# Rotary attention's slot order changed, and the second expert layer computed with its output transposed

**Profiler page.** The page is one execution under the profiler, slowest core; times in us unless marked ns, Lnnn a source line. Parts: engine busy times, 40 slices in busy tenths (PEclk is TensorE's granted clock), DMA queues, the critical chain, the costliest instruction groups (busy, mean ns, idle before and its releaser), DMA issues. The chain is left out here.

```text
span 1558.0 us, 23573 instructions
## 1 busy us (share of the span) xinstructions
PE 1328.2 (85%) x8284; PEld 1044.3 (67%) x8284; DVE 931.6 (60%) x1833; ACT 683.5 (44%) x1548; POOL 680.1 (44%) x586
## 2 busy tenths in 40 slices
PE   5799738888888887885889848979999999999898
PEld 5799733443443443444879847758898989899777
DVE  6455567767557556535885857646555555555465
ACT  2354314544445444422425314346555555555553
POOL 5556444865765755436524444454111111111153
PEclk9999957999999999995879978989999999999999
DMA  7454130000000000005435130021000000000101
GB/s 273 149 170 141 39 74 1 0 1 1 0 1 1 1 1 1 1 2 191 160 99 179 44 103 25 1 75 61 1 2 1 1 2 1 1 1 1 65 15 41
DMA packets 51274, 75.12 MB, mean 48 GB/s; under 512 B 4032, under 2 KB 42080, under 8 KB 51168
## 3 DMA queue, kind: packets, MB, share of 16 engines
q1 hardware_dynamic: 48096, 65.30, 12.7%
q0 software_dynamic: 3072, 8.39, 1.7%
HBM read 57.17 MB, written 16.52 MB: 47 GB/s over the span
## 5 line engine op out<-in xcount | busy, mean ns | idle before, releaser
L832 POOL TENSOR_TENSOR gqa_PS<-gqa_PT 128x512 f32<-128x512 f32 x128 | 161.0, 1279 | 165.4 <-ACT gqa_PT L899 87.8
L937 DVE TENSOR_REDUCE gqa_M<-gqa_A_ps 128x2 f32<-128x1024 f32 x126 | 153.2, 1216 | 100.1 <-PE gqa_A_ps L1085 99.9
L899 ACT ACTIVATE gqa_PT<-gqa_ring 128x512 f32<-128x512 f32 x256 | 138.9, 595 | 150.7 <-PE gqa_ring L1093 150.7
L1322 POOL TENSOR_TENSOR win_E<-win_E,win_inverse 128x512 f32<-128x512 f32 x64 | 66.6, 1041 | 303.8 <-DVE win_inverse L1445 303.8
L1360 ACT ACTIVATE win_E<-win_S_ps,win_negmax 128x128 f32<-128x128 f32 x256 | 90.7, 366 | 129.9 <-DVE win_negmax L1441 129.9
L1104 PE MATMUL gqa_V_ps<-gqa_PT,gqa_V 128*64 128x512 f32 x512 | 126.6, 615 | 17.7 <-DVE gqa_sumT L947 12.6
L284 POOL TENSOR_TENSOR moe_wi_l<-moe_wi_raw,moe_wi_h 128x2048 fp32r<-128x2048 f32 x16 | 73.9, 4618 | 134.4 <-ACT moe_wi_h L318 134.4
L540 PE MATMUL moe_bank<-moe_wo_h,moe_h_h 128*128 128x256 f32 x384 | 113.9, 297 | 18.5 <-DVE moe_h_l L447 18.4
L335 ACT ACTIVATE moe_hg<-moe_bank 128x320 f32<-128x320 f32 x128 | 56.1, 438 | 148.1 <-PE moe_bank L529 143.6
L540 PE MATMUL moe_bank<-moe_wo_l,moe_h_h 128*128 128x256 f32 x384 | 111.8, 291 | 0.0
L540 PE MATMUL moe_bank<-moe_wo_h,moe_h_l 128*128 128x256 f32 x384 | 111.7, 291 | 0.0
(11 more groups left out here) (279 smaller groups left out, 3934.5 us busy)
## 6 DMA issues: line engine op xcount, KB each, us to landing
moe_wi_raw<-in_L_ffn_wi SPq DMA_DIRECT2D x16, 1024.0 KB, 5.1
moe_wo_raw<-in_L_ffn_wo SPq DMA_DIRECT2D x16, 1024.0 KB, 8.2
moe_xg<-slots SPq DMA_DIRECT2D x16, 256.0 KB, 7.6
expert_rows<-moe_ys SPq DMA_DIRECT2D x16, 256.0 KB, 2.2
slots<-moe_h_l SPq DMA_DIRECT2D x5, 512.0 KB, 9.6
all_X<-in_L_attn_x SPq DMA_DIRECT2D x4, 512.0 KB, 5.9
win_raw<-in_L_attn_Wo SPq DMA_DIRECT2D x8, 256.0 KB, 2.8
win_raw<-in_L_attn_Wq SPq DMA_DIRECT2D x6, 256.0 KB, 2.8
```

Source lines behind the costliest of these rows:

```text
L832: nc.gpsimd.tensor_tensor(PS[:, i, f, :], PT[:, f, 2 * i, :], PT[:, f, 2 * i + 1, :], ALU.add).then_inc(s["add"], 1)
L899: nc.scalar.activation(PT[:, f, k, :], ring[:, bank_of("S", g, k, f), :], ACT.Exp, scale=SCALE).then_inc(s["ex"], 1)
L937: nc.vector.tensor_reduce(M[:, j, p, :], first_scores(g, j)[:, :, 0:L], AX.X, ALU.max).then_inc(s["mx"], 1)
L1322: nc.gpsimd.tensor_tensor(E[:, t % 2, :, :], E[:, t % 2, :, :], inverse[:, t % 2, :].unsqueeze(2).to_broadcast([P, BLK * PAIRS, KEYS]), AL ...
```

**Old kernel.**

- measured: 1551.03, 1555.67, 1561.24 us, median 1555.67
- profiled execution: 1559.77 us, its span 1558.0 us
- busy: PE 1328.2 us (85%), DVE 931.6 (60%), ACT 683.5 (44%), POOL 680.1 (44%)
- mean granted clock: 0.94 of full
- first expert phase: 0 to about 190 us
- rotary attention: about 190 to 700 us; PE busy 356.7 of the 420 us from 280 to 700
- second expert phase: about 700 to 906 us

**Task.**

```python
def _L0_ffn_ref(inputs, gate_weight, wi, wo):            # E=8 experts, C=320 slots each
    gate = (tokens @ gate_weight.T).astype(jnp.float32)
    probs = softmax(gate); top1_idx = argmax(gate)
    ...                                                   # rank in the expert, kept if rank < C
    dispatch_data = jnp.einsum('tec,th->ech', sec_mask_f, tokens)
    h = jnp.einsum('ech,ehi->eci', dispatch_data, wi)     # 256 -> 1024
    h = jax.nn.gelu(h, approximate=False)
    expert_out = jnp.einsum('eci,eih->ech', h, wo)        # 1024 -> 256
    ans = jnp.einsum('tec,ech->th', combine_weights, expert_out)

def _L0_attn_ref(x, W_attn, W_out, b_out):               # 16 heads of 16, 4 kv heads, values of 64
    qkv = x @ W_attn
    q, k = _apply_rope(q, sin, cos), _apply_rope(k, sin, cos)
    scores = jnp.einsum('bkgqd,bkld->bkgql', qg, k) / D_K ** 0.5
    probs = softmax(scores, axis=-1)
    ctx = jnp.einsum('bkgql,bkle->bkgqe', probs, v)
    return ctx @ W_out + b_out

x = x + 0.5 * _L0_ffn_ref(_layernorm(x), ...)
x = x + _L0_attn_ref(_layernorm(x), ...)
x = x + 0.5 * _L0_ffn_ref(_layernorm(x), ...)
x = x + 0.5 * _L1_ffn_ref(_layernorm(x), ...)
x = x + _L1_attn_ref(_layernorm(x), ...)
x = x + 0.5 * _L1_ffn_ref(_layernorm(x), ...)
```

**Patch.** Expert phase: the second layer takes the output weights as stationary operand and the 320 tokens as columns (8 blocks x 2 feature tiles x 3 products), so the result is transposed. ScalarE evacuates it to yt, TensorE transposes it back (six transposes) after the second hidden block of the next expert's first layer, and VectorE copies it out. Rotary attention: the fourth scores of a pair move to the head of the next slot, the comparison products of a pair stay within one slot, the order of products is changed, and the output weights are loaded, rounded and split later, as is the bias addition.

```diff
--- before.py
+++ after.py
@@ -110,12 +110,12 @@
     CAP = int(1.25 * NTOK / E)
     CAP = max(CAP + CAP % 2, 4)
     KF = FF // P
-    TS = [0, P, CAP - P]
     LASTW = CAP - 2 * P
     HRING = 3
     QS = 4
     QT = T // QS
     ZROWS = 4
+    BACK = 2
     FILLS = E * CAP // (ZROWS * P)
 
     with ExitStack() as stack:
@@ -164,16 +164,17 @@
         hg = mem.sb("hg", [P, KF, CAP], F32)
         h_h = mem.sb("h_h", [P, KF, CAP], F32R)
         h_l = mem.sb("h_l", [P, KF, CAP], F32R)
+        yt = mem.sb("yt", [P, KD, CAP], F32)
         ys = mem.sb("ys", [P, 3, D], F32)
         ready = 0 if x_src is not None else 1
         zeros = h_l
         bank = [mem.ps(f"bank{i}", [P, 512]) for i in range(8)]
         gate_ps, rank_ps, tr_ps, gw_ps = bank[0:2], bank[4:6], bank[2:4], bank[6]
-        hp, yp, xp = bank[0:3], bank[3:6], bank[6:8]
+        hp, yp, xp = bank[0:3], bank[3:5], bank[6:8]
 
         s = {n: mem.sem(n) for n in (
             "gw_in const fill zeroed mvs rsd xn tr xev logit lm exp oh rk idx scat "
-            "t_done xs_hi xs_lo w_hi wi_lo wo_lo m1 gelu h_split m2 y_sb y_out gTs round dve pool").split()}
+            "t_done xs_hi xs_lo w_hi wi_lo wo_lo m1 gelu h_split m2 yt_sb yt_done y_sb y_out gTs round dve pool").split()}
         x_in = [mem.sem(f"x_in{q}") for q in range(QS)]
         if prepare:
 
@@ -249,7 +250,7 @@
                 sp.dma_start(y_dram[bass.ds(e * CAP, 2 * P), :].rearrange("(c p) d -> p c d", p=P),
                              ys[:, 0:2, :]).then_inc(s["y_out"], 16)
                 sp.dma_start(y_dram[bass.ds(e * CAP + 2 * P, LASTW), :],
-                             ys[P - LASTW:P, 2, :]).then_inc(s["y_out"], 16)
+                             ys[0:LASTW, 2, :]).then_inc(s["y_out"], 16)
 
             in_pairs(sp, E, expert)
             sp.wait_ge(s["y_out"], 32 * E)
@@ -336,6 +337,11 @@
                 if not (isinstance(e, int) and e == E - 1):
                     slots_hi(e + 1)
                     split_hi(e + 1, g + j, 1 - j)
+                act.wait_ge(s["m2"], e + 1)
+                wait(act, s["yt_done"], e)
+                for k in range(KD):
+                    last = nc.scalar.activation(yt[:, k, :], yp[k][:, 0:CAP], ACT.Copy)
+                last.then_inc(s["yt_sb"], 1)
 
             split_hi(0, 0, 0)
             slots_hi(0)
@@ -437,8 +443,16 @@
 
             rounds = Chain(dve, s["round"])
 
+            def results(e):
+                dve.wait_ge(s["yt_done"], e + 1)
+                wait(dve, s["y_out"], 32 * e)
+                nc.vector.tensor_copy(ys[:, 0:2, :], xp[0][:, :].rearrange("p (t d) -> p t d", d=D))
+                nc.vector.tensor_copy(ys[0:LASTW, 2, :], xp[1][0:LASTW, 0:D]).then_inc(s["y_sb"], 1)
+
             def expert(e, g, j):
                 for c in range(KF):
+                    if c == BACK and not (isinstance(e, int) and e == 0):
+                        results(e - 1)
                     n = KF * e + c
                     own.n = base + n
                     dve.wait_ge(s["gelu"], n + 1)
@@ -452,14 +466,10 @@
                     for i, (_, _, at) in enumerate(PIECES):
                         if at == e:
                             round_piece(i)
-                dve.wait_ge(s["m2"], e + 1)
-                wait(dve, s["y_out"], 32 * e)
-                for i in range(3):
-                    last = nc.vector.tensor_copy(ys[:, i, :], yp[i][:, 0:D])
-                last.then_inc(s["y_sb"], 1)
 
             slots_lo(0)
             in_pairs(dve, E, expert)
+            results(E - 1)
 
         @block.tensor
         def _(pe):
@@ -511,6 +521,7 @@
             def transpose_slots(e, g, j):
                 pe.wait_ge(xg_in[j], 32 * (g + 1))
                 wait(pe, s["xs_lo"], e)
+                wait(pe, s["y_sb"], e - 1)
                 for k in range(KD):
                     for c in range(3):
                         rows = P if c < 2 else LASTW
@@ -518,10 +529,21 @@
                                                    ident[0:rows, 0:rows])
                 last.then_inc(s["t_done"], 1)
 
+            def transpose_results(e):
+                pe.wait_ge(s["yt_sb"], e + 1)
+                for c in range(3):
+                    rows = P if c < 2 else LASTW
+                    for k in range(KD):
+                        last = nc.tensor.transpose(xp[c // 2][0:rows, (c % 2 * KD + k) * P:(c % 2 * KD + k + 1) * P],
+                                                   yt[:, k, c * P:c * P + rows], ident[:, :])
+                last.then_inc(s["yt_done"], 1)
+
             def expert(e, g, j):
                 pe.wait_ge(s["xs_lo"], e + 1)
                 pe.wait_ge(s["wi_lo"], e + 1)
                 for c in range(KF):
+                    if c == BACK and not (isinstance(e, int) and e == 0):
+                        transpose_results(e - 1)
 
                     wait(pe, s["gelu"], KF * e + c - HRING + 1 if c >= HRING else KF * e - (KF - 1 - c) % HRING)
                     steps = [(a, b, k) for a, b in ((wi_h, xs_h), (wi_h, xs_l), (wi_l, xs_h)) for k in range(KD)]
@@ -532,17 +554,18 @@
                 if not (isinstance(e, int) and e == E - 1):
                     transpose_slots(e + 1, g + j, 1 - j)
                 pe.wait_ge(s["wo_lo"], e + 1)
-                wait(pe, s["y_sb"], e)
+                wait(pe, s["yt_sb"], e)
                 for c in range(KF):
                     pe.wait_ge(s["h_split"], KF * e + c + 1)
-                    for i, t0 in enumerate(TS):
-                        for n, (a, b) in enumerate(((h_h, wo_h), (h_h, wo_l), (h_l, wo_h))):
-                            last = nc.tensor.matmul(yp[i][:, 0:D], a[:, c, t0:t0 + P], b[:, j, c, :],
+                    for k in range(KD):
+                        for n, (a, b) in enumerate(((wo_h, h_h), (wo_l, h_h), (wo_h, h_l))):
+                            last = nc.tensor.matmul(yp[k][:, 0:CAP], a[:, j, c, k * P:(k + 1) * P], b[:, c, :],
                                                     start=(c == 0 and n == 0), stop=(c == KF - 1 and n == 2))
                 last.then_inc(s["m2"], 1)
 
             transpose_slots(0, 0, 0)
             in_pairs(pe, E, expert)
+            transpose_results(E - 1)
 
 
 class Gathered:
@@ -629,12 +652,12 @@
 
 
 
+
     def slot(g):
         b, p = g // PAIRS, g % PAIRS
 
-        def ahead(step):
-            n = NT * (g + 1) + step + 1
-            return [("A", n // NT, n % NT)] if n < NT * NP else []
+        def ahead(j):
+            return [("A", g + 1, j)] if g + 1 < NP else []
 
         def turned(c, *names):
             return [("T", c, n) for n in names] if c < n_batch else []
@@ -642,38 +665,37 @@
         def rows(c, half, *tiles):
             return [("Y", c, half, j) for j in tiles] if c >= 0 else []
 
-        extra = {0: (turned(b, "K1"), [], [], []),
-                 1: ([], turned(b + 1, "F0"), turned(b + 1, "F1"), turned(b + 1, "F2")),
-                 2: (turned(b + 1, "F4"), turned(b + 1, "F3"), [], turned(b + 1, "F6")),
-                 3: (turned(b + 1, "F8"), turned(b + 1, "F5"), turned(b + 1, "F7"), turned(b + 1, "F9")),
-                 4: ([], rows(b - 1, 1, 0), [], rows(b - 1, 1, 1)),
-                 5: ([], rows(b - 1, 1, 2), [], rows(b - 1, 1, 3)),
-                 6: (turned(b + 1, "K0"), rows(b, 0, 0), [], rows(b, 0, 1)),
-                 7: ([], rows(b, 0, 2), [], rows(b, 0, 3))}[p]
+        extra = {0: (turned(b, "K1"), [], []),
+                 1: (turned(b + 1, "F0"), turned(b + 1, "F1"), turned(b + 1, "F2")),
+                 2: (turned(b + 1, "F4"), turned(b + 1, "F3"), turned(b + 1, "F6")),
+                 3: (turned(b + 1, "F8"), turned(b + 1, "F5"), turned(b + 1, "F7", "F9")),
+                 4: (rows(b - 1, 1, 0), [], rows(b - 1, 1, 1)),
+                 5: (rows(b - 1, 1, 2), [], rows(b - 1, 1, 3)),
+                 6: (rows(b, 0, 0), turned(b + 1, "K0"), rows(b, 0, 1) + turned(b + 1, "TA0")),
+                 7: (rows(b, 0, 2), [], rows(b, 0, 3))}[p]
+
+        def scored(c, k):
+            return [("S", c, k, 0), ("S", c, k, 1)] if c >= 0 else []
 
         def rows_of(step):
             if p == 0:
                 return [("I", b + 1, step)]
             return [("E", 2 * (PAIRS // 2 + g - 1) + step // 2)] if g <= PAIRS // 2 and step % 2 else []
 
-        def scored(k):
-            return [("S", g, k, 0), ("S", g, k, 1)]
-
-        steps = ([("H", g - 2)] if g > 1 else []) + ([("V", g - 1, 1)] if g else []) + ahead(0) + scored(0)
-        steps += rows_of(0) + extra[0] + ([("N", b + 1)] if p == 1 else [])
-        steps += ahead(1) + scored(1) + ([("U", g - 1)] if g else []) + extra[1]
-        steps += ([("R", g - 1)] if g else []) + rows_of(1)
         c, q = (g + 2) // PAIRS, (g + 2) % PAIRS
-        steps += ahead(2) + rows_of(2) + scored(2) + [("V", g, 0)] + turned(c, f"TA{q}") + extra[2]
-        steps += ([("C", g - 1)] if g else []) + ahead(3) + scored(3)
-        steps += rows_of(3) + extra[3]
```

(44 more changed lines are left out.)

**Effect.** Change in run time: -2.5%.

The changed kernel takes 1517.33 us (median of 1516.14 to 1519.69) against 1555.61 us before (1551.03 to 1561.24): ratio 0.9745, 95% interval 0.9716 to 0.9775. The profiled execution of the changed kernel has a span of 1514.5 us, against 1558.0.

The account below looks back on a forecast made before the run. It took in-order TensorE to pace the rotary slots through waits at full clock, and to bound the expert layers: 1555.7 - 28 (slots) - 4 (head) - 3 (experts) = about 1521 us; predicted 1522 us, range 1503 to 1548.

Parts of the forecast that it names:

- the wait of the comparison product for VectorE's row maxima: Rotary slots: second comparison product waits for VectorE's reduction, 29.4 us in all; three quarters, 22 us, taken as removed.
- its wait for the evacuation of the query transpose: Rotary slots: a slot's last comparison product waits on a transpose issued just ahead, 17.9 us; nearly all, 16 us, removed.
- gave back 10 us: Rotary slots: waits moving elsewhere; GpSimd's additions must be ready for key sums within about 5 us of slot start.
- the fear that these additions would come 2 us late in each slot: Rotary slots, strongest opposite case: GpSimd's additions release key sums and exponentials later, 64 us lost against 38 gained, 1575 us.
- The term of the slots: Rotary slots: 22 and 16 us of waits removed, 10 us given back, leaving 28 us saved.
- The prediction's 14.7 us a slot: Rotary stage, about 230 to 700 us: 32 slots of 14.7 us each, paced by in-order TensorE.
- the clock full in this stage: Rotary stage: TensorE's clock is full, so time comes from the waits inside a slot.
- 4 us forecast: Head of rotary stage: moving output weights' load and bias additions away relieves the gathers and VectorE, 4 us saved.
- 8 us gained by shorter second layers in both phases: Expert layers, bound by TensorE: about 0.5 us saved for each of 16 experts, 8 us.
- 5 us lost at the two ends: Last expert of each phase: added evacuations, transposes and handoffs before its copies cost 2.4 us twice, 5 us.
- the six transposes of the result: Expert second layer: transposing the result back gives back 1.16 us or slightly more of the shorter products' gain.
- The end of a phase: Last expert of each phase: two evacuations (0.77 us), transposes (1.2 us) and handoffs before its copies, 2.4 us.

**Why the prediction was right, and where its terms were off.**

**The main cause is the new slot order of rotary attention, as forecast.** With that order alone the kernel went from 1557.62 to 1528.97 us, ratio 0.9819 (0.9768 to 0.9870), with the slots at 418.5 us instead of 442.7. The expert layers alone gave 0.9951 and the later output weights and bias alone 0.9947. (A slot is the work on one pair of heads, 32 in all; "the slots" is the time from the first to the last scores.)

**The waits that were to go did go.** TensorE takes its products in order, and in nearly every slot it waited at two places. The prediction took 22 us off the wait of the comparison product for VectorE's row maxima and 16 off its wait for the evacuation of the query transpose. Measured: 29.4 to 8.1 us, and 17.9 to 1.4 us. Putting either one back into the changed kernel took away all of the gain: ratio to the kernel before 1.0028 with the transpose late again, 1.0041 with the second comparison product early again.

**What was to be given back was put in the wrong place.** The prediction gave back 10 us because the key sums would wait for GpSimd's additions. That wait is 0.2 us; the fear that these additions would come 2 us late in each slot, 1575 us in all, did not come true. Instead TensorE waits 11.0 us for the column of maxima that the second query transpose of a pair (TB) needs, and 5.5 us (three times, 1.3 before) for the next sequence's normalised rows, which it now reaches before VectorE is through. On the other side the value products' waits, which the prediction left out, fell from 12.6 to 4.8 and from 5.1 to 1.5 us.

**The term of the slots was too large: 28 us forecast, 19.8 measured.** Idle time is not where it failed. Here is TensorE over the slots, before the change and after it:

```profile
240.00:683.00 443.00, 377.03 (x2018) 184.74 (x2017) 274.83 (x402) 205.23 (x383) 270.78 (x295) 0.99 0.00 1
```

```profile
230.00:653.00 423.00, 393.17 (x2026) 186.79 (x2024) 279.07 (x403) 200.70 (x383) 273.93 (x300) 0.97 0.00 1
```

The columns are the stretch, its length, and the busy time of TensorE, its weight loads, VectorE, ScalarE and GpSimd, each with its number of instructions, then the granted clock as a share of full, DMA share and GB/s. TensorE was idle for 66.0 us before and for 29.8 after, so 36 us of waits went, more than the 28 forecast; but its busy time rose by 16.1 us, which the prediction put at nothing. The whole forecast came out near (1522 us against 1517.33) because the other terms were too small by 10.4 us together (head 3.6, expert phases 6.8) where this one was too large by 8.2: the nearness of the sum is in part luck. (The prediction's 14.7 us a slot divides the whole stage by 32; from the first to the last scores it was 13.8.) How much the slots gain also varies from trace to trace, as with the slot order alone they gained 24.2 us.

**The clock took part of it.** The prediction called the clock full in this stage and priced no change of it. Counted in stretches of 5 us over the slots, length times missing share of clock was 5.1 us before and is about 11.5 after, so some 6 of the 16 us. The third and fourth sequences, before the change:

```profile
465.00:580.00 115.00, 99.27 (x546) 50.60 (x544) 70.63 (x103) 53.65 (x101) 73.31 (x87) 1.00 0.00 1
580.00:673.00 93.00, 76.22 (x406) 35.03 (x402) 54.80 (x84) 41.48 (x77) 44.12 (x37) 1.00 0.00 1
```

and after it:

```profile
444.00:556.00 112.00, 104.69 (x546) 50.98 (x544) 72.94 (x103) 52.25 (x100) 73.15 (x85) 0.97 0.00 1
556.00:641.00 85.00, 79.37 (x411) 35.72 (x410) 56.53 (x86) 41.41 (x78) 44.72 (x36) 1.00 0.00 1
```

The last sequence has no next one to prepare; it went from 93 to 85 us with the clock at 1.00. The third went from 115 to 112 us only. TensorE's idle time in it fell by 8.4 us (15.7 to 7.3), but the same 546 instructions took 5.4 us more of busy time, at a clock of 0.97.

The full level is 2.4 GHz and the lower one half of it; what a drop costs can be read in the run with the slot order alone, where the same slot, with the same waits, came once with a drop and once without one: 16.56 us and 14.99 us, so 1.6 us.

The drops come behind waits of TensorE, but not behind each. With the query transpose late again, value products took 3.18 us instead of 1.94 behind two waits of 0.74 and 0.88 us. The two drops of the changed kernel behind a wait of 2.2 us for the rows vanished, with that wait, when the first transposes of the next sequence's rows came a step later (slots 416.0 instead of 422.9 us). But with the slot order alone a wait of 2.14 to 2.16 us for the rows came three times, and one drop followed. What decides it these runs do not show. The Trainium skill, page "TensorE: Matmul & The Clock Gate", section "HAM oscillation — how this bites in real kernels", tells of a kernel whose clock fell again and again, behind each wait of TensorE for a transfer; by that rule the clock falls behind waits, and the traces here agree only in part, as the same wait was followed by a drop in one slot (key sums 3.11 us) and by none in another (1.94 us).

The third sequence has two drops, 3.2 us by that price. The rest of the rise in busy time, here 2 us and about 10 in all slots, I ascribe to short waits that lie inside the records of products, which include their drain: in the last sequence too, at full clock, busy time rose by 3.2 us, and over all slots the records of the scores' products alone rose from 52.9 to 60.2 us. That is argued, not shown.

**The head was under-priced: 4 us forecast, 7.6 measured.** The head of the rotary stage is the stretch from its first transfer to the first key transpose. With the output weights and the bias moved later and nothing else changed it went from 37.8 to 30.3 us. Two costs stood in it. The first gathers took 6.3 us to land beside the 1 MB load of the output weights and 2.8 without it, and the first transposes of rows came 4.0 us earlier. VectorE's rotation operations took 1.55 us (two together) and 1.86 us beside GpSimd's bias addition and split of the output weights, 0.49 and 0.23 without them, and that stretch became 3.5 us shorter. The Trainium skill, page "GPSIMD Engine Reference", section "1. Specifications", states that GpSimd shares its SBUF interfaces with VectorE, with contention where a VectorE instruction runs in a 2-port mode or reads two SBUF inputs. By that rule the trace agrees, as these slowed operations read two.

**The expert layers: the pace was near, the rest was not.** Forecast were 8 us gained by shorter second layers in both phases, 5 us lost at the two ends, 3 net; measured are 2.6 and 7.2 us. In the first phase the last product came 4.2 us earlier (138.9 us after the first load instead of 143.1), as the 4 us per phase said. Its make-up differs: the six transposes of the result take 0.58 us from start to start and not 1.16, but a new gap of about 0.6 us stands ahead of the next layer, in which GpSimd's rests of the weights are waited for (0.43 us in one case). The end of a phase, with the last expert's evacuations, transposes and copies, costs 1.6 us and not 2.4:

```profile
181.93 0.31 PE L562 MATMUL moe_bank<-moe_h_l,moe_wo_h 128*128 128x320 f32 x1
183.10 0.87 PE L537 MATMUL moe_bank<-all_ident,moe_yt 128*128 128x128 f32 x6 [0.86 <-ACT moe_yt L343]
```

From the last product to the stage's first transfer it is 5.95 us (181.93 to 187.88), where it was 4.31 (186.15 to 190.46). The second phase was not bound by TensorE alone, which the prediction missed: there VectorE, which also rounds the dense layer's weights, was busy 39 of the 40 us from 755 to 795 us before the change. TensorE's waits for its split hidden values went from 18.4 to 6.6 us, and 9.8 us of waits for the result's copy came in their place. How much of the 4.6 us by which the second phase gained more than the first comes from that (VectorE's copies no longer stand ahead of the next splits) and how much from the clock was not separated.

**What to carry to other kernels.**

Where an in-order engine waits for a short chain through another engine at the same place of every slot, put independent products between the two ends until the chain fits in; look at all such waits together, since putting either of the two back cost the whole gain here. Count what new arrivals the faster engine will meet at the slots that are different from the rest (here the change of sequence), and spread what waits remain. At the head of a stage, hold back loads and additions that nobody needs yet: here the gathers and VectorE's operations, which everybody waited for, ran slower beside them, and holding them back brought 7.5 us. Before taking a removed wait as time won, ask whether the busy time will stay: here 16 of 36 us went to it.

**What the runs showed of the hardware that I had not expected.**

The same sum of waits can cost very different amounts of clock. Before the change TensorE was idle for 66 us of the 443 us of the slots, up to 1.2 us at a time, and from 265 us on the granted clock stayed at 1.00; with the query transpose late again it was idle for 69 us in the changed order, and the clock was reduced in 19 of 88 stretches of 5 us (length times missing share 20.4 us), with the slots at 464.7 us instead of 442.7. What differs in the order is that two waits of 0.7 to 0.9 us stand 1.9 us apart at the head of a slot; that this is the reason is argued and not shown.

Nor does the same wait always cost the same. In one execution of the slot order alone, waits of 1.00 and 0.47 us were followed by value products of 3.62 us and waits of 0.98 and 0.48 us by the same products in 1.94 us; the slots took 15.68 and 14.00 us.

Two VectorE additions that take 0.49 us together took 1.55 us beside a GpSimd addition, and a subtraction of 0.23 us took 1.86 us beside that and the next GpSimd operation. Gathers beside a 1 MB load took more than twice as long to land (6.3 us against 2.8).
